# A graph network layer pair: normalization placed between search groups, keys on two queues, destinations first, and other groups for the last turnings and the second MLP layer

## The edit

Prelude: of the transfer of the keys, half of the partitions goes on SyncE's queue and half on ScalarE's, behind `x`. The norm's passes over `x` (mean, subtraction, sum of squares) are done after search groups 1, 2 and 3; the other passes follow the search, ahead of the check of the order of the ids. Edge loop: the groups without a turning are 5 and 15 instead of 5 and 13, so ScalarE's second copy in the last group falls away; the second MLP layer is issued in group 14 ahead of its turning; the mask `dst_oh` of half 0 is made in double group 1 instead of 0; for the first tile the destinations are loaded ahead of the records.

```diff
@@ -203,7 +203,8 @@
             sp.wait_ge(key_ready, 1)
             ids = srct[:, :]
             windows = bass.AP(ids.tensor, ids.offset, [ids.ap[0], [BS, EB], [1, P]])
-            sp.dma_start(keys_d.rearrange("(p b) c -> p b c", b=EB), windows).then_inc(keys_out, 16)
+            keys_3 = keys_d.rearrange("(p b) c -> p b c", b=EB)
+            sp.dma_start(keys_3[0:EP // 2], windows[0:EP // 2]).then_inc(keys_out, 16)
             sp.wait_ge(pad_out, 16)
             sp.wait_ge(frow_ready, 1)
             sp.dma_start(first_d[0:WB * P].rearrange("(b p) -> b p", p=P), frow[:, :]).then_inc(frow_out, 16)
@@ -228,6 +229,11 @@
             act.dma_start(xn[:, 0:NT - 1, :],
                           x[0:(NT - 1) * P, :].rearrange("(t p) f -> p t f", p=P)).then_inc(x_in, 16)
             act.dma_start(xn[0:TAIL, NT - 1, :], x[(NT - 1) * P:N, :]).then_inc(x_in, 16)
+            act.wait_ge(key_ready, 1)
+            ids = srct[:, :]
+            windows = bass.AP(ids.tensor, ids.offset, [ids.ap[0], [BS, EB], [1, P]])
+            keys_3 = keys_d.rearrange("(p b) c -> p b c", b=EB)
+            act.dma_start(keys_3[EP // 2:EP], windows[EP // 2:EP]).then_inc(keys_out, 16)
             act.wait_ge(xc_ready, 1)
             act.activation(sq[:, :, :], xc[:, :, :], ACT.Square).then_inc(sq_ready, 1)
             act.wait_ge(var_ready, 1)
@@ -259,7 +265,7 @@
             pool.memset(vb[:, :, :, DH:DH + 1], 1.0).then_inc(pool_done, 1)
             pool.wait_ge(past_ready, 1)
             pool.wait_ge(first_ready, 1)
-            pool.wait_ge(keys_out, 16)
+            pool.wait_ge(keys_out, 32)
             for b in range(WB):
                 pool.indirect_dma_start(
                     out=krow[:, b, :], out_offset=None, in_=keys_d,
@@ -324,6 +330,8 @@
             dve.tensor_tensor(srct[:, :], srct[:, :], dstt[:, :], ALU.bitwise_or).then_inc(key_ready, 1)
             dve.nop().then_inc(dstf_ready, 1)
 
+            LN_AT = 1
+            assert LN_AT + 2 < len(rgroups)
             for g, blocks in enumerate(rgroups):
                 dve.wait_ge(rowp_ready, g + 1)
                 n = len(blocks)
@@ -333,22 +341,40 @@
                 link(dve.tensor_tensor(less[:, blocks, :], rows[:, :, 0:EB],
                                        thr[:, blocks].unsqueeze(2).to_broadcast([P, n, EB]), ALU.is_lt))
                 dve.tensor_reduce(first_c[:, blocks], less[:, blocks, :], axis=AX.X, op=ALU.add).then_inc(rowp_used, 1)
+                if g == LN_AT:
+                    dve.wait_ge(x_in, 32)
+                    link(dve.tensor_reduce(mean[:, :], xn[:, :, :], axis=AX.X, op=ALU.add))
+                    link(dve.tensor_scalar(mean[:, :], mean[:, :], 1.0 / D, None, ALU.mult))
+                elif g == LN_AT + 1:
+                    dve.tensor_tensor(xc[:, :, :], xn[:, :, :], mean[:, :].unsqueeze(2).to_broadcast([P, NT, D]),
+                                      ALU.subtract).then_inc(xc_ready, 1)
+                elif g == LN_AT + 2:
+                    dve.wait_ge(sq_ready, 1)
+                    link(dve.tensor_reduce(rstd[:, :], sq[:, :, :], axis=AX.X, op=ALU.add))
+                    dve.tensor_scalar(rstd[:, :], rstd[:, :], 1.0 / D, LN_EPS, ALU.mult, ALU.add).then_inc(var_ready, 1)
             dve.wait_ge(rowp_used, len(rgroups))
             link(dve.scalar_tensor_tensor(out=first[:, :], in0=cnt[:, :], scalar=float(EB), in1=first_c[:, :],
                                           op0=ALU.mult, op1=ALU.add))
             link(dve.tensor_scalar(first_c[:, :], first[:, :], float(NB - 1), None, ALU.min))
             dve.tensor_copy(first_i[:, :], first_c[:, :]).then_inc(first_ready, 1)
+            dve.wait_ge(turnp_ready, 1)
+            dve.tensor_copy(frow[:, :], turnp[0:WB, 0:P]).then_inc(frow_ready, 1)
+
+            dve.wait_ge(eps_in, 16)
+            link(dve.tensor_scalar(eps1[:, :], eps1[:, :], 1.0, None, ALU.add))
+            dve.wait_ge(std_ready, 1)
+            link(dve.reciprocal(rstd[:, :], rstd[:, :]))
+            link(dve.scalar_tensor_tensor(out=sq[:, :, :], in0=xc[:, :, :], scalar=0.0,
+                                          in1=rstd[:, :].unsqueeze(2).to_broadcast([P, NT, D]),
+                                          op0=ALU.max, op1=ALU.mult))
+            dve.nop().then_inc(h_ready, 1)
             unsorted = less[0:EP, :, :].rearrange("p a b -> p (a b)")[:, 0:EC]
             link(dve.tensor_tensor(unsorted, dstf[:, 0:EC], dstf[:, 1:EC + 1], ALU.is_gt))
             dve.tensor_reduce(bad[:, :], unsorted, axis=AX.X, op=ALU.add).then_inc(bad_ready, 1)
-            dve.wait_ge(turnp_ready, 1)
-            dve.tensor_copy(frow[:, :], turnp[0:WB, 0:P]).then_inc(frow_ready, 1)
-
-            dve.wait_ge(x_in, 32)
-            link(dve.tensor_reduce(mean[:, :], xn[:, :, :], axis=AX.X, op=ALU.add))
-            link(dve.tensor_scalar(mean[:, :], mean[:, :], 1.0 / D, None, ALU.mult))
-            dve.tensor_tensor(xc[:, :, :], xn[:, :, :], mean[:, :].unsqueeze(2).to_broadcast([P, NT, D]),
-                              ALU.subtract).then_inc(xc_ready, 1)
+            dve.wait_ge(part_ready, 1)
+            dve.tensor_tensor(xc[:, :, :], sq[:, :, :], hpart[:, :, 0, :], ALU.subtract).then_inc(rest_ready, 1)
+            dve.scalar_tensor_tensor(out=xn[:, :, :], in0=sq[:, :, :], scalar=eps1[:, 0:1], in1=xn[:, :, :],
+                                     op0=ALU.mult, op1=ALU.add).then_inc(xe_ready, 1)
 
             dve.wait_ge(fback_in, 32)
             link(dve.tensor_tensor(fnext[:, :], fnext[:, :], frow[:, :], ALU.subtract))
@@ -364,22 +390,6 @@
             link(dve.tensor_tensor(fl[:, 4:5], fl[:, 2:3], fl[:, 3:4], ALU.mult))
             link(dve.tensor_tensor(fl[:, 5:6], fl[:, 4:5], fl[:, 1:2], ALU.mult))
             link(dve.tensor_copy(flag_i[:, :], fl[:, 5:6]))
-
-            dve.wait_ge(sq_ready, 1)
-            link(dve.tensor_reduce(rstd[:, :], sq[:, :, :], axis=AX.X, op=ALU.add))
-            dve.tensor_scalar(rstd[:, :], rstd[:, :], 1.0 / D, LN_EPS, ALU.mult, ALU.add).then_inc(var_ready, 1)
-            dve.wait_ge(eps_in, 16)
-            link(dve.tensor_scalar(eps1[:, :], eps1[:, :], 1.0, None, ALU.add))
-            dve.wait_ge(std_ready, 1)
-            link(dve.reciprocal(rstd[:, :], rstd[:, :]))
-            link(dve.scalar_tensor_tensor(out=sq[:, :, :], in0=xc[:, :, :], scalar=0.0,
-                                          in1=rstd[:, :].unsqueeze(2).to_broadcast([P, NT, D]),
-                                          op0=ALU.max, op1=ALU.mult))
-            dve.nop().then_inc(h_ready, 1)
-            dve.scalar_tensor_tensor(out=xn[:, :, :], in0=sq[:, :, :], scalar=eps1[:, 0:1], in1=xn[:, :, :],
-                                     op0=ALU.mult, op1=ALU.add).then_inc(xe_ready, 1)
-            dve.wait_ge(part_ready, 1)
-            dve.tensor_tensor(xc[:, :, :], sq[:, :, :], hpart[:, :, 0, :], ALU.subtract).then_inc(rest_ready, 1)
 
             def convert(g):
                 n = len(groups[g])
@@ -526,7 +536,7 @@
         def tiles_of(batch):
             return range(4 * batch, min(4 * batch + 4, NT))
 
-        turn_slots = [hg for hg in range(1, NH) if hg not in (5, 13)]
+        turn_slots = [hg for hg in range(1, NH) if hg not in (5, 15)]
         assert len(turn_slots) == NBATCH
 
         dve_batches = {3: 3, 8: 6, 10: 7}
@@ -566,11 +576,19 @@
                 sp.dma_start(q_d[:, at], qt[:, :]).then_inc(q_out, 16)
 
             with sp.If(fast == 1):
+                def load_dst(par, firsts):
+                    for w, first in enumerate(firsts):
+                        sp.dma_start(dst_w[:, par, :, w, :],
+                                     dstf_d[bass.ds(first, CWIN)].rearrange("(h p k) -> p h k", h=2, k=CK)
+                                     ).then_inc(dst_in[par], 16)
+
                 def tile(b, par, windows, turns, node, attend):
                     if windows:
                         firsts = [sp.value_load(coarse_i[0:1, bass.ds(b * CPT + w, 1)], min_val=0, max_val=E - CWIN)
                                   for w in range(CPT)]
                         late(sp, rel_ready, 2 * b - 2)
+                        if isinstance(b, int) and b == 0:
+                            load_dst(par, firsts)
                         for h in range(2):
                             if h == 1 and attend and not (isinstance(b, int) and b == 3):
                                 store_node(b - 4)
@@ -579,11 +597,8 @@
                                 sp.dma_start(attr_w[:, h, w, :, :].rearrange("p k c -> p (k c)"),
                                              attr[bass.ds(first, CWIN), :].rearrange("(h p k) c -> h p (k c)", h=2, k=CK)[h]
                                              ).then_inc(attr_in[h], 16)
-                            if h == 0:
-                                for w, first in enumerate(firsts):
-                                    sp.dma_start(dst_w[:, par, :, w, :],
```

(12 more changed lines are left out.)

## The computation

```python
def _L0_gnn_ref(h, edge_attr, src, dst, W1, b1, W2, b2, eps):
    m = h[src] + edge_attr
    aggr = jax.ops.segment_sum(m, dst, num_segments=N_NODES)
    hidden = jax.nn.relu(aggr @ W1 + b1)
    mlp_out = hidden @ W2 + b2
    return (1.0 + eps[0]) * h + mlp_out

def _L1_gnn_ref(embeds, qW, kW, vW, rows, cols):
    q = (embeds[rows] @ qW).reshape(e, HEADS, dh)
    k = (embeds[cols] @ kW).reshape(e, HEADS, dh)
    v = (embeds[cols] @ vW).reshape(e, HEADS, dh)
    scores = jnp.clip(jnp.einsum('ehd,ehd->eh', q, k), -10.0, 10.0)
    exp_s = jnp.exp(scores)
    norms = jax.ops.segment_sum(exp_s, rows, num_segments=nvar)[rows]
    w = exp_s / (norms + 1e-08)
    res = jax.ops.segment_sum(w[:, :, None] * v, rows, num_segments=nvar).reshape(nvar, d)
    return embeds + res

h = jnp.maximum(_layernorm(x, axis=-1), 0.0)
x = x + _L0_gnn_ref(h, edge_attr_96, src, dst, W1, b1, W2, b2, eps)
h = jnp.maximum(_layernorm(x, axis=-1), 0.0)
x = x + _L1_gnn_ref(h, qW, kW, vW, src, dst)
```

## Baseline

| what | value |
|---|---|
| time, median of 3 | 3056.19 us (3055.84 to 3062.16) |
| profiled execution, its own time | 3059.69 us |
| its span | 3057.9 us |
| busy over the span | PE 73%, DVE 89%, ACT 74%, POOL 52% |
| prelude | 0 to about 126 us |
| edge loop | about 128 to about 1090 us |
| attention | from there to the end |

### Its profile

How to read it: one execution, slowest core, us unless ns; L and a number is a source line. 1 busy time by engine, 2 the same in 40 slices (tenths; PEclk the granted TensorE clock), 3 DMA queues, 4 the chain that set the end, 5 groups by cost and what they waited for, 6 DMA issues and landing times. The chain is left out here.

```text
span 3057.9 us, 73312 instructions
## 1 busy us (share of the span) xinstructions
PE 2223.5 (73%) x23141; PEld 1055.9 (35%) x23141; DVE 2729.4 (89%) x3788; ACT 2266.5 (74%) x3445; POOL 1598.4 (52%) x941
## 2 busy tenths in 40 slices
PE   4398888888888866667666666666666666666666
PEld 3277777777777731111111111111111111111111
DVE  5788888888888859999999999999999999999998
ACT  0266666666666658888888887888888878888887
POOL 1511111111111127777777777777777777777776
PEclk9799999999999979999999999999999999999999
DMA  5588777878878733332333333333333333333332
GB/s 157 140 294 277 275 274 274 276 275 281 281 277 277 261 122 88 85 91 82 90 83 90 85 88 85 88 89 86 88 85 90 87 85 88 87 88 87 84 87 56
DMA packets 318177, 449.81 MB, mean 147 GB/s; under 512 B 118228, under 2 KB 279580, under 8 KB 317942
## 3 DMA queue, kind: packets, MB, share of 16 engines
q1 hardware_dynamic: 258239, 282.06, 31.9%
q10 hardware_dynamic: 58903, 163.27, 14.7%
q0 software_dynamic: 800, 1.64, 0.2%
HBM read 268.78 MB, written 178.07 MB: 146 GB/s over the span
## 5 line engine op out<-in xcount | busy, mean ns | idle before, releaser
L1306 POOL TENSOR_TENSOR wa<-wa,counts 128x968 f32<-128x968 f32 (+1 forms) x637 | 1424.2, 2236 | 503.4 <-ACT wa L1286 503.4
L1220 PE MATMUL sca<-qb,kb 32*128 32x484 f32 (+1 forms) x2548 | 698.1, 624 | 615.8 <-DVE wa L1354 597.8
L1323 DVE SCALAR_TENSOR_TENSOR wb<-scb,counts 128x968 f32<-128x968 f32 (+1 forms) x637 | 741.4, 1164 | 56.9 <-issue 7.3
L1354 DVE TENSOR_SCALAR wa<-sca 128x968 f32<-128x968 f32 (+1 forms) x637 | 734.5, 1153 | 0.0
L1282 ACT ACTIVATE scb<-scb 128x968 f32<-128x968 f32 (+1 forms) x637 | 611.1, 959 | 156.0 <-DVE scb L1349 156.0
L1220 PE MATMUL scb<-qb,kb 32*128 32x484 f32 (+1 forms) x2548 | 698.1, 624 | 0.0
L1286 ACT ACTIVATE wa<-wa 128x968 f32<-128x968 f32 (+1 forms) x637 | 642.0, 1008 | 26.5
L1233 PE MATMUL acc<-wb,vb 128*32 128x484 f32 (+1 forms) x2548 | 647.6, 587 | 2.5 <-POOL wa L1306 2.5
L1233 PE MATMUL acc<-wa,vb 128*32 128x484 f32 (+1 forms) x2548 | 647.6, 587 | 0.0
L1220 PEld LDWEIGHTS sca<-qb,kb 32*128 32x128 f32 x2548 | 193.6, 185 | 1164.0 <-DVE wa L1354 1130.2
L962 ACT ACTIVATE slab<-grp 128x392 f16<-128x392 f32 x784 | 384.0, 497 | 266.8 <-PE grp L1068 225.3
(11 more groups left out here) (159 smaller groups left out, 2013.9 us busy)
## 6 DMA issues: line engine op xcount, KB each, us to landing
count_d<-rowsT ACTq DMA_DIRECT2D x294, 512.0 KB, 3.1
counts<-count_d SPq DMA_DIRECT2D x588, 242.0 KB, 2.6
attr_w<-in_edge_attr SPq DMA_DIRECT2D x392, 240.0 KB, 3.7
counts<-count_d SPq DMA_DIRECT2D x49, 232.0 KB, 2.6
keys_d<-srct SPq DMA_DIRECT2D x1, 6875.0 KB
dst_w<-dstf_d SPq DMA_DIRECT2D x196, 5.0 KB, 3.4
count_d<-rowsT ACTq DMA_DIRECT2D x49, 64.0 KB, 3.3
q_d<-qt SPq DMA_DIRECT2D x49, 64.0 KB, 2.6
```

The costliest lines, as they stand in the source:

```text
L1220: last = pe.matmul(bank, kb[32 * q:32 * q + 32, t * P:(t + 1) * P], qb[32 * q:32 * q + 32, par, 0:wd], start=True, stop=True)
L1306: pool.tensor_tensor(wa[:, r, :, 0:wd], wa[:, r, :, 0:wd], cnt[:, t % C, 0:wd].unsqueeze(1).to_broadcast([P, 2, wd]), ALU.mult).then_inc(w ...
L1323: dve.scalar_tensor_tensor(out=wb[:, ring(t), :, 0:wd], in0=scb[:, (par + t) % 2, :, 0:wd], scalar=REST_LO, in1=cnt[:, t % C, 0:wd].unsque ...
L1354: dve.tensor_scalar(wa[:, r, :, 0:wd], sca[:, :, 0:wd], CLIP, -CLIP, ALU.min, ALU.max).then_inc(clip_a, 1)
```

## Expected

TensorE was taken to pace the edge loop, with VectorE limiting what is left. Loop 43, prelude 7 and first tile 3 us sum to 53 us, so 3004 us, 8 in 10 between 2984 and 3030 us.

## Timing with the edit

Run time went down by 1.8%.

The changed kernel takes 3003.85 us (median of 4, 3000.49 to 3005.27) against 3056.02 us (median of 4) for the kernel before: 52 us less by the medians. The recorded ratio is 0.9819, 95% interval 0.9804 to 0.9834, which is 51 to 60 us less. The forecast was 3004 us in 2984 to 3030 us.

What follows compares the result with a forecast made beforehand.

Steps and rivals of the forecast that it cites:

- Both waits should mostly go, at most 1.8 us a tile: Edge loop: TensorE's waits for ScalarE's slab copy (0.93 us) and before the second MLP layer (0.87 us) mostly go.
- VectorE limits what is left; I take 0.9 us a tile, 43 us: Edge loop: VectorE's 1.50 us slack at the query/key copy limits the gain; 0.9 us times 48 tiles, 43 us.
- 0.5 us of new wait: Edge loop: VectorE reaches the first node step before the later second layer is done, an estimated 0.5 us a tile.
- 7 us net in the prelude: Prelude: one collision fewer and keys landing sooner, against a search that ends later, gain 7 us net.
- a few us: Prelude: the keys, whose landing starts GpSimd's gathers at 71 us, land a few us sooner.
- one collision fewer: Prelude: one gather fewer meets a 5.06 us VectorE pass, which makes it take 5.59 instead of 1.13 us.
- the feared hold: Prelude: the wait for x, now inside the search, holds the search until after the keys land; part of the 3070 us case.
- 3 us in the first tile: First tile: destinations loaded ahead of records start the subtraction about 2 us sooner; with the later mask, 3 us.
- The rival, in which late one-hots cost TensorE more than it gained: Edge loop: VectorE waits about 1 us a tile, its one-hots come late; with the x hold 3070 us; slower 3%.

## Looking back

### Why the prediction was right

**The main cause.** TensorE paces the edge loop (busy 176 of 200 us before, 184 after), and the change took two waits for ScalarE out of each tile by putting the last two turnings in groups 13 and 14: 0.93 us for the slab copy, which stood behind two turning copies in a row, and 0.87 us for the copy of the hidden values, which now has a whole turning to hide behind. With only the changed prelude and the old loop the kernel took 3041.1 us, with all of the change 3003.85: the loop's part is 37 us of the 53 (3056.6 - 3003.85). With the old places of the turnings alone put back it took 3027.7 us, and both waits were there again, at 0.95 and 0.68 us. This is the largest single part, 24 us. ScalarE's timeline of the kernel before has the first wait:

```profile
608.79 0.59 ACT L947 ACTIVATE rowsT<-tp 128x512 f32<-128x512 f32 x1
...
610.00 0.28 ACT L947 ACTIVATE rowsT<-tp 128x128 f32<-128x128 f32 x1 [0.61 <-ACT rowsT L947]
...
610.93 1.45 ACT L962 ACTIVATE slab<-grp 128x392 f16<-128x392 f32 x3 [0.65 <-ACT rowsT L947]
```

The two turning copies are only 0.87 us of work, but 2.14 us pass from the start of the first to the next slab copy, since ScalarE also issues a store behind each of them (0.34 and 0.37 us) and stands still around it. TensorE's product behind that slab copy starts at 611.48 us, after 0.78 us of waiting.

**"Both waits should mostly go, at most 1.8 us a tile": right.** The first fell from 38.2 to 0.9 us in 800 us, the second left the list.

**"VectorE limits what is left; I take 0.9 us a tile, 43 us": too large, and the reason given for it didn't hold.** The step took VectorE's slack of 1.50 us a tile at the key copy as what bounds the gain, less 0.5 us of new wait. The key copies, one a tile, came 18.99 us apart before (911.4 over 48) and 18.26 us after (876.7 over 48): 0.72 us a tile, 34.7 us. The new wait of VectorE for the second layer was 0.81 us and not my 0.5 us, but at the same time an old wait of 0.88 us a tile (35.3 over 40) for ScalarE's square root in the second norm went, which the step didn't count. And the slack wasn't a budget: VectorE still waits 1.07 us a tile at the key copy, and with the mask alone put back, when the loop gains 0.95 us a tile, all of 1.49 us. What is left of TensorE's waits comes from a chain. The timeline of VectorE in the kernel after:

```profile
611.38 0.26 DVE L748 TENSOR_TENSOR x<-pn,xe 128x96 f32<-128x96 f32 x1 [0.81 <-PE pn L1031]
...
613.04 0.15 DVE L755 TENSOR_SCALAR rstd<-rstd 128x1 f32<-128x1 f32 x1
613.28 0.57 DVE L805 TENSOR_TENSOR code_oh<-iota_g,codes 128x784 f16<-128x784 f16 x1
613.76 0.68 DVE L808 TENSOR_TENSOR lane_oh<-place_g,lanes 128x1024 f16<-128x1024 f16 x1
```

and TensorE's row behind it:

```profile
614.58 0.36 PE L1081 MATMUL grp<-code_oh,lane_oh 128*128 128x98 f16 x4 [0.88 <-DVE lane_oh L808]
```

From the second layer's result VectorE does seven short dependent steps (611.38 to 613.2) and two one-hots before TensorE may go on, and TensorE, out of other work, waits 0.88 us of that.

**What the price left out: the moved mask.** I counted the mask's move as a part of the gain in the first tile and gave it no cost in the loop. In fact the mask (0.82 us) had stood just where VectorE now waits 0.81 us, and moved behind the one-hots it delays the next ones: TensorE's weight loads wait 0.38 us a tile that they don't wait with the mask in its old place. With the mask alone put back the kernel took 2991.8 us, 12 us less, and 18.04 instead of 18.26 us a tile. This is the missing 0.2 us a tile, and a part of the change that made the kernel slower than it could be. So the loop's 0.9 us a tile came within 0.2 us by a bound that didn't bind and a cost that was left out: partly luck.

**The second layer's own place: not priced at all.** I put its gain down to the turning before it. With the layer alone put back into group 13, behind that turning, the kernel took 3010.8 us, 7 us more. TensorE waited for slab copies again (0.87 us a tile), where the product of group 14 comes behind the layer and ScalarE idles 0.97 us for it.

**The pieces of the loop don't add.** Put back one at a time from the full change, the turnings are worth 24 us, the layer's place 7 us and the mask's place -12 us; with about 3 us in the first tile that is 22 us of the 37. With the turnings in their old places, the layer's, the mask's and the first tile's new places together gain 13 us (3041.1 - 3027.7); with the turnings in their new places the same three, taken one at a time, sum to about -2 us (7 - 12 + 3). Which of them interact no run separates.

**"7 us net in the prelude": half of what it gave.** The stage behind it begins 14.4 us sooner, and with the prelude alone changed the kernel gains 15.5 us. Two steps were mis-sized. The keys didn't land "a few us" sooner: the first gather starts at 57 instead of 71 us. With the second queue alone (the norm in its old place) it starts at 59.1 us, so the queue does nearly all of this: from 44 to 50 us two queues move 237 GB/s where one moves 166, and one is still at work from 62 to 70 us, at 66 GB/s. And there wasn't one collision fewer: four gathers are slow (4.32, 4.68, 4.72 and 5.72 us) as four were before, because they start earlier, into the passes that are left. The two parts add, though each by another way. With the keys on one queue the stage behind begins at 118.8 us, with the norm in its old place at 118.2, with both changes at 111.4, with neither at 125.8: each gives about 7 us. The norm's new place alone leaves one slow gather instead of four, but the first one starts at 76.3 instead of 71.0 us. The second queue starts them 12 to 19 us sooner, and one to three more of them are slow. The search ends 1.1 us later (53.66 against 52.59 us for its last instruction), and `x` had arrived when VectorE asked for it, so the feared hold didn't come.

The Trainium skill, page "SBUF — State Buffer", section "Who interferes with whom", says that a VectorE instruction with two SBUF inputs contends with a GpSimd instruction that reads SBUF, and that `tensor_reduce` never does on this chip. The traces agree for the indirect gathers: 0.94 us beside a 5.03 us reduction, 5.62 us beside a 5.06 us two-input pass. The same section also has a probe in which `tensor_tensor`, unlike `tensor_copy`, wasn't seen to stall a DMA. Here one with two inputs in SBUF did (the 5.06 us pass beside the gather of 5.62 us is a `tensor_tensor`), and for these gathers the measurement decides.

**"3 us in the first tile": right.** From the stage's first instruction to the first subtraction it is 6.0 instead of 9.3 us.

So the total of 53 us was right to 1 us (52.2 by the medians) with a loop term 8 us too large (43 for 34.7) and a prelude term 7 us too small (7 for 14.4): errors that cancelled, which is luck. (3056.2 less 53 is 3003 us; the forecast said 3004.) The rival, in which late one-hots cost TensorE more than it gained, has its mechanism in the trace, 0.90 us a tile, but against 1.8 us gained.

What stays open: how much of the 0.90 us would go if the first node step were split or moved, and why the old and new places in the loop interact; neither was tried.

### What to carry to other kernels

When two engines hand work back and forth, a wait is taken out by what stands between producer and consumer: put an independent block there, and issue the product that a third engine waits for ahead of the long block, not behind it. After each such move look again at the engine that now waits first, and leave its fillers in that gap; a mask of 0.82 us moved out of a gap of 0.81 us cost 12 us here. Moves inside one loop are not worth a fixed sum each: here three moves that gained 13 us together with the old order of the turnings summed, one at a time, to about -2 us with the new one. Price the prelude's parts each from its own rows (what starts a gather, what it meets), since a right sum can hide two wrong terms.

### What the runs showed of the hardware that I had not expected

- One transfer of 6875 KB from 110 partitions in pieces of 512 B ran at 166 GB/s with the transfer engines 66% busy (44 to 50 us, keys on one queue) and at 217 GB/s from 36 to 44 us; as two halves on two queues it ran at 237 and 238 GB/s. The first gather, which waits for all of it, started at 71.0 and at 59.1 us with all else the same in the prelude.
- A gather issued by GpSimd takes 0.94 us beside a 5.03 us VectorE reduction of 128x4704 and 4.67 to 5.62 us when it meets a VectorE pass with two inputs of that size (keys on two queues, norm in its old place).
- Gathers that start 19 us sooner can end only 7 us sooner: the first starts at 57.0 instead of 76.3 us, the stage behind at 111.4 instead of 118.8 us, and four of them meet two-input passes instead of one.
